# A two-layer attention kernel on eight cores: another order of loading and of bias work at its start

**Trace summary.** The page is one execution under the profiler, slowest core; times in us unless marked ns, Lnnn a source line. Parts: engine busy times, 40 slices in busy tenths (PEclk is TensorE's granted clock), DMA queues, the critical chain, the costliest instruction groups (busy, mean ns, idle before and its releaser), DMA issues.

```text
span 520.7 us, 13358 instructions; the slowest of 8 cores (511.7 to 520.7 us)
## 1 busy us (share of the span) xinstructions
PE 449.6 (86%) x4598; PEld 412.3 (79%) x4598; DVE 412.5 (79%) x1277; ACT 403.3 (77%) x934; POOL 200.8 (39%) x293
## 2 busy tenths in 40 slices
PE   3786888799999899999989978888899989998757
PEld 3676777689988889989979867777789978977747
DVE  1556989997997997997886999999977998797212
ACT  2425968889988779879978888988799898979323
POOL 1244211455355346254355364414342534521410
PEclk9996957799999999999999999999899999999959
DMA  5574853223221121123022142231301221300000
GB/s 136 189 149 116 185 141 81 63 59 86 64 72 47 39 59 38 47 59 82 7 61 63 32 118 67 71 84 50 95 22 42 59 65 45 94 27 3 21 0 20
DMA packets 56003, 35.90 MB, mean 69 GB/s; under 512 B 6016, under 2 KB 52096, under 8 KB 55936
## 3 DMA queue, kind: packets, MB, share of 16 engines
q1 hardware_dynamic: 51760, 27.44, 21.0%
q10 hardware_dynamic: 4176, 7.60, 5.4%
HBM read 13.53 MB, written 1.05 MB: 28 GB/s over the span
## 4 chain that ended last, share of the span: by engine, by line
PE 55%; DVE 23%; ACT 8%; issue 6%; SPq 3%; DMA 3%; POOL 2%; ACTq 0%; DVEq 0%; PEldq 0%; POOLq 0%
PE PT L1014 11%; PE T L972 10%; PE T L974 8%; PE T L973 8%; PE SC L1003 5%; DVE PL L802 5%; PE AV L1030 5%; DVE PR L783 4%; ACT PR L638 3%; PE T L1050 3%; PE T L952 2%; DVE bn L813 2%; DVE rest L853 2%; DVE WL L759 2%; DMA smalls<-small 1%
## 5 line engine op out<-in xcount | busy, mean ns | idle before, releaser
L802 DVE TENSOR_TENSOR PL<-PT,PH 128x512 f16<-128x512 f32 (+1 forms) x208 | 131.4, 642 | 23.2 <-ACT PH L625 22.6
L625 ACT ACTIVATE PH<-PT 128x512 f16<-128x512 f32 (+1 forms) x208 | 115.5, 565 | 30.2 <-PE PT L1014 26.4
L1014 PE MATMUL PT<-ident,PR 128*128 128x128 f32 x768 | 125.3, 286 | 14.9 <-ACT PR L638 9.4
L638 ACT ACTIVATE PR<-PR,nmax 128x256 f32<-128x256 f32 (+1 forms) x288 | 120.7, 480 | 7.3 <-DVE nmax L783 5.7
L1014 PEld LDWEIGHTS PT<-ident,PR 128*128 128x128 f32 x768 | 88.9, 146 | 24.3 <-ACT PR L638 16.9
L1003 PE MATMUL SC<-KS,QS 96*128 96x256 bf16 (+1 forms) x416 | 78.9, 278 | 7.7 <-ACT PR L638 2.5
L972 PE MATMUL T<-XH,WH 128*128 128x256 f32 x232 | 74.7, 322 | 6.4 <-DVE XL L822 4.1
L1030 PE MATMUL AV<-V,PH 128*128 128x49 bf16 x768 | 66.5, 188 | 4.2 <-DVE PL L802 3.0
L576 POOL TENSOR_TENSOR hl<-hf,hh 128x512 fp32r<-128x512 f32 x32 | 41.1, 1286 | 72.1 <-ACT hh L713 71.8
L973 PE MATMUL T<-XL,WH 128*128 128x256 f32 x232 | 67.9, 293 | 0.0
L974 PE MATMUL T<-XH,WL 128*128 128x256 f32 x232 | 67.7, 292 | 0.0
(11 more groups left out here) (133 smaller groups left out, 1057.6 us busy)
## 6 DMA issues: line engine op xcount, KB each, us to landing
QS<-parts SPq DMA_DIRECT2D x156, 64.0 KB, 2.7
KS<-parts SPq DMA_DIRECT2D x156, 64.0 KB, 2.6
X<-weights ACTq DMA_DIRECT2D x17, 256.0 KB, 3.7
ctx_tok<-ctx_in SPq DMA_DIRECT2D x9, 256.0 KB, 3.0
spare<-weights ACTq DMA_DIRECT2D x6, 256.0 KB, 4.6
hf<-weights ACTq DMA_DIRECT2D x6, 256.0 KB, 2.8
X<-x SPq DMA_DIRECT2D x5, 256.0 KB, 3.7
mask_add<-mask SPq DMA_DIRECT2D x5, 256.0 KB, 3.9
```

What stands on the lines that cost most here:

```text
L625: act.activation(PH[j % RING_T][:, blocks(a), :], PT[j % 2][:, blocks(a), :], ACT.Copy).then_inc(sem("p_high"), 1)
L638: ins = act.activation(probs, scored, ACT.Exp, bias=nmax[:, j % RING_P, qt:qt + 1], scale=-1.0)
L802: dve.tensor_tensor(PL[j % RING_T][:, at, :], PT[j % 2][:, at, :], PH[j % RING_T][:, at, :], ALU.subtract).then_inc(sem("p_low"), 1)
L1014: ins = pe.transpose(PT[j % 2][:, block_of(kc, qt), :], PR[:, j % RING_P, qt, kc * P:(kc + 1) * P], ident[:, :])
```

**Starting point.**

| what | value |
|---|---|
| time, median of 3 | 522.24 us (521.83 to 522.83) |
| time of the profiled execution | 522.5 us |
| its span, slowest core (spans of all: 511.7 to 520.7) | 520.7 us |
| PE / DVE / ACT / POOL busy | 449.6 / 412.5 / 403.3 / 200.8 us |
| transfers, mean | 35.90 MB, 69 GB/s |

**Task.**

```python
# layer 0
t = norm(x, g1, be1)
x = x + attn(t, mask, Wq, bq, Wk, bk, Wv, bv) @ Wo.T + bo
x = x + ctx @ Wg.T + bg
x = x + relu(norm(x, g2, be2) @ W1.T + b1) @ W2.T + b2
# layer 1
x = x + block_sparse_causal_attn(norm(x, n1_g, n1_b), qkv_w, router) @ sa_out_w.T + sa_out_b
x = x + cross_attn(norm(x, n2_g, n2_b), ctx, ca_in_w, ca_in_b) @ ca_out_w.T + ca_out_b
x = x + relu(norm(x, n3_g, n3_b) @ ff_w1.T + ff_b1) @ ff_w2.T + ff_b2
```

**Change tried.**

- The small values (biases, gains, shifts) are the first transfer of SyncE's queue; the first sequence is the second.
- The bias rows are loaded on one partition (5 KB and 1 KB instead of 640 KB and 128 KB). TensorE spreads each over 128 partitions by a product with a row of ones; rows 1 and 4, which have no value bias, get such a product of their own. VectorE copies the result from PSUM, where it added to the loaded row before.
- The bias work of VectorE is a step of its own (y) with its own place in the order, apart from the low half (u). The copies of gains (g) are a step too, and the constants of GpSimd (p).
- The key parts of the first sequence are sent by ScalarE's queue; the query parts, and all later keys, stay on SyncE's.
- The order strings of all five engines are new; a staging tile now is free when its start product, too, is done.

```diff
-START_PRODUCTS = [n for n in UNITS if n in NORM_OF or n in ROW_OF]
+PLAIN_ROWS = {"row1": 1, "row4": 4}
+START_PRODUCTS = [n for n in UNITS if n in NORM_OF or n in ROW_OF] + list(PLAIN_ROWS)
+BIAS_STEPS = [n for n in UNITS if n in SP_OF or n == "v2"] + list(PLAIN_ROWS)
...
     "tensor": (
-        "uuuubbbuubububbubussbsbstsutbststabatusbatatbusustaasatsuatstaustassaatstsuttasastuaastttsaasasatbts"
+        "uubbbuububbububusbsstsbtastustsabsbtsuatatsstaatbasatsbsaatsutuatstussatsaautatstsuatuaastasustuastu"
...
     "vector": (
-        "unuutubuuuububunuutmmuumbmlmlmmlublluuullummbuusmmlmluslmulmlmuumlmlsmlmululmlusunmmllmsmlmtttmllbml"
+        "ngyutunyuuybyubyyuuybuyutmmmuulmmulbyymlmlbulmmluusmlmlumsllmybmulylumumlyysmlmuulmlymlulsmuyyulmmyu"
...
+        gate_row = sb("gate_row", [1, D])
+        one_row = sb("one_row", [1, P])
...
                     sp.dma_start(QS[r][at, :, :], parts[c][:, pq, 0, :]).then_inc(sem(f"stack{r}"), 16)
-                    sp.dma_start(KS[r][at, :, :], parts[c][:, pk, 1, :]).then_inc(sem(f"stack{r}"), 16)
+                    if g:
+                        sp.dma_start(KS[r][at, :, :], parts[c][:, pk, 1, :]).then_inc(sem(f"stack{r}"), 16)
...
+            sp.dma_start(smalls[:, :], small).then_inc(sem("small_loaded"), 16)
             load_x(0)
-            sp.dma_start(smalls[:, :], small).then_inc(sem("small_loaded"), 16)
-            sp.wait_ge(*loaded(1))
-            sp.dma_start(R[:, :, :], rows[:, 0:5, :]).then_inc(sem("rows_loaded"), 16)
-            sp.dma_start(bg_row, rows[:, 5, :]).then_inc(sem("bg_loaded"), 16)
+            sp.dma_start(R[0:1, :, :], rows[0:1, 0:5, :]).then_inc(sem("rows_loaded"), 16)
+            sp.dma_start(gate_row[:, :], rows[0:1, 5, :]).then_inc(sem("rows_loaded"), 16)
...
+            def stack_keys(g, c):
+                act.wait_ge(sem("qk_low"), 2 * g + c + 1)
+                r = ring(g, c)
+                for slot, pk in enumerate(KSLOTS):
+                    act.dma_start(KS[r][slot * HD:(slot + 1) * HD, :, :],
+                                  parts[c][:, pk, 1, :]).then_inc(sem(f"stack{r}"), 16)
...
-            def split_low(u, n):
+            def bias_step(u):
...
+                elif u[0] != "v":
+                    r = (ROW_OF | PLAIN_ROWS)[u]
+                    dve.tensor_copy(R[:, r, :], T[p % 2][:, 0, :]).then_inc(last, 1)
...
                 else:
-                    pe.wait_ge(sem("bv_spread"), int(u[1]) + 1)
-                    for kc in range(KC):
-                        ins = pe.matmul(T[p % 2][:, 0, :], bv_spread[:, kc, 0:P], in_stage(n)[:, kc, :],
-                                        start=(kc == 0), stop=(kc == KC - 1))
+                    pe.wait_ge(sem("rows_loaded"), 32)
+                    r = (ROW_OF | PLAIN_ROWS)[u]
+                    ins = pe.matmul(T[p % 2][:, 0, :], one_row[:, :], R[0:1, r, :], start=True, stop=u in PLAIN_ROWS)
+                    if r == 0:
+                        pe.matmul(T[p % 2][:, 0, :], one_row[:, :], gate_row[:, :], start=False, stop=False)
+                    if u in ROW_OF:
+                        n = U[u]
+                        pe.wait_ge(*loaded(n))
+                        pe.wait_ge(sem("bias_read"), count(BIAS_STEPS, "v" + u[1]))
+                        for kc in range(KC):
+                            ins = pe.matmul(T[p % 2][:, 0, :], bv_spread[:, kc, 0:P], in_stage(n)[:, kc, :],
+                                            start=False, stop=(kc == KC - 1))
```

More of the change, by code:

```diff
@@ new lines @@
+        "uastsatftsatsabasftbbffffbbstbbftatsaaftftsasfasaffsfftaffstfasffbstftftaafffstfatbsbatsfsfffattaasb"
+        "bstsfabsbatstaffsatbfftssafftffbffasatfftassbtbfffbfstafabfsbsttfafafftasbstbatatsafbbtasfsfbasftsaf"
+        "tffatfsftfsfffatfsfsabafafttffastbtsafsffaafststbbstabftsabaffssbtftafbtfasstftfaasfftsafftfassttfaa"
+        "sfatsffsttaasbtsfaastfbbstffasttsaffastabstbtaasfssttasafftbaastffatsfftfastsffstfafftbsaastabfstast"
+        "ffftsaaafbstbtsfasafbbtatbtastsbsaatsatbsabsstaftbbaststafsttsasaftbsabtastabstsatabatsbasttsbatsats"
@@ L120 @@
+        "aatsbfstabtsfataasftsatbsatstbatssabatsatbstsabatsatsstatbsaasbtfstasbtbtsaasfatfatsatsttasbafstsffs"
+        "atabsfaftasbtfstfaatfsfaatsfftssftfasttsbafatsafftasftasfstbbstafftsabtaabastsabtstastsbatsaatbtsfba"
+        "atsfsftbbsatsatbasftsbtaasaftftsaffstafsftsfafatffsaftfsstafftstsaaftsffaatstafsfsttasastfatsaatffst"
+        "asftftsfftaafsaftftffaffaafaffffffffffffffffffffff"
     ),
     "scalar": (
-        "wuuwwuntuwuwbuwuuwwwbubwuwuwnuwtwuueubwhweehehehbehweuuuhwhwbuuwuwewweheuhehuwheehuewuhheueewhuehhuh"
@@ L123 @@
[L123 to L127, removed]
@@ L128 @@
-        "eehheehtehhehheehehnhetehefghehfeghhfgfgtntfgffggfg"
+        "wuunwwtuuwbwuwbunwukubwwutuwkeehuuheuwbweehhwebehuhwuehewuhweehwhebuuehwheuhuwuhwweheewehuhwueheuhwe"
+        "uwwuhhueuehueheehhntettebhehebnhbtehhehfgehfgeehfghenefhghehethtethbehehehbnehetehhbnfgethfegehfhgeh"
+        "efegbhentethhtebehhhehebnhhetnbehfegthefgehhfhgeefeghehhttehhbeeehehbnhetnbehfthgheeehfghhefheeghefh"
+        "geheheehehbthtehehbehheeehehbnheethnhefghetehhfgeehhfgehefheghebhheeethhebheebhhntheehtehheebethheeh"
@@ L129 @@
+        "hehhbeeehnbheehthehnhebeehehehehebhtehhehehehbehehtehethehehebheheheehbehhtehbehheehehenehthehtnfthe"
+        "gehehfehehgeehfeghehehfgehhebehehtehbehehehbhenhtehehethehhetbehheebhehnetheheehfhgbefheghefehgehfhe"
+        "gehehehtehhehehenhetehhefghehefghheefhghfgtntfgffggfg"
     ),
     "vector": (
-        "unuutubuuuububunuutmmuumbmlmlmmlublluuullummbuusmmlmluslmulmlmuumlmlsmlmululmlusunmmllmsmlmtttmllbml"
-        "fsnnlbmlmmltbmlmllmmslmlmtlsmlmlmlmlfsmllmttllbmsmfnlmlnbmltnlmmmbsmlltbmllmbsmllmmbfttltlmslmmbflml"
@@ new lines @@
+        "llumyumlsyumnylmllmsutttmmblfnbnmlltmlslmlbmlmmlsmlmlmllftmltstmlmblmfnnmlbslmmltmlnblmmsltmbmllmblm"
+        "smlbtfmtlltmmbllsfnmmllnbmsltmblmlltmmlmslmllmsfmlltmtmlblmsfmnnlbmlmltmblmtslmllmlmmlmsllmmlmlslmfm"
+        "lmlmbtsltmllmbmmllfmnslmnmllbmtllsmmllmmlsmltlmmlmmsllmlmlfmblstlmbmlfnnbllmsmtlmltmlmmslbmmltlmlmlm"
+        "lsmbflnlmmbslmltlmlmlmsmbmllmlmsmlbltmllmslmfmlmlblmltmsmltmllmmlsmlblmlmsmlmblmtlmlbmlmsflnmllmnmlt"
+        "slmtmlmltmlslmlmlmmlsmlmllmmmlslbmflmltmlbmlfmslnlmbmsllmtmllmtlsmlmltbmmlflnmblsmmltlmmlslmmblmllms"
@@ L138 @@
+        "lmmlmlmlmslmlftmllmfnmslmllmtmsllmmlmllmslllsftfntfffff"
     ),
     "gpsimd": (
-        "nbrbknkbbboboornorkobnnborrfbffoofkobnonbnfbrffookfbonbonrforbffofobnnbrobffofforobnrbnofboffrfobonr"
-        "bobrnooborbobonboorobbobonnbofbofofofrrbobonboronbboofrbfoffonoofffofornr"
+        "pnnbkbbbbopokboonorokbnrbnfrrfoobffobnnbrpkorfbnffkofobornnobrbffffoobnnrofbfrrobfofoobnobnbofforffo"
+        "bbonbonrobboonrrbobobooboobnonobfbfororffboonbrobornbobrfobfoffonofrfooffonr"
     ),
     "sync": (
-        "xmmkkkkxxcmkmckwxckkmckkkckkkckckkkkckkckkkksksss"
+        "xmmkkkkxxcmkcwkcxmkmkckkkkckkckkkkckckkkckkskksss"
@@ L400, in free_to_use @@
             elif bank < 2:
-                eng.wait_ge(sem("start_read"), len(START_PRODUCTS))
+                eng.wait_ge(sem("bias_read"), len(BIAS_STEPS))
         def bank(name, stage_name, b):
@@ L462, in load_x @@
                     sp.wait_ge(sem("w_low"), STAGED[b])
+                    sp.wait_ge(sem("start_product"), len(START_PRODUCTS))
                 sp.dma_start(X[b][:, :, :], x_v[b]).then_inc(sem(f"x_loaded{b}"), 16)
@@ L515, in _ @@
             pool.memset(ident[:, :], 0.0).then_inc(sem("pool_zeroed"), 1)
-            pool.memset(sparse[:, :, :], 0.0).then_inc(sem("pool_zeroed"), 1)
             pool.memset(mhalf[:, :], -0.5).then_inc(sem("pool_zeroed"), 1)
-            for n in range(2):
-                pool.memset(V[n][:, :, :, 3 * HD:VC], 1.0).then_inc(sem("ones_set"), 1)
+            pool.memset(one_row[:, :], 1.0).then_inc(sem("pool_zeroed"), 1)
             pool.wait_ge(sem("pool_zeroed"), 3)
@@ L522, in _, with constants @@
                                pattern=[[-1, P]], channel_multiplier=1).then_inc(sem("ident_ready"), 1)
[L524 to L527, removed]
+            def constants(n):
+                if n < 2:
+                    pool.memset(V[n][:, :, :, 3 * HD:VC], 1.0).then_inc(sem("ones_set"), 1)
+                    return
+                pool.memset(sparse[:, :, :], 0.0).then_inc(sem("pool_zeroed"), 1)
+                pool.wait_ge(sem("pool_zeroed"), 4)
+                for t in range(TT):
+                    pool.affine_select(out=sparse[:, t, :], in_=sparse[:, t, :], compare_op=ALU.is_ge,
+                                       fill=FUTURE, base=P * t, pattern=[[-1, S]],
+                                       channel_multiplier=1).then_inc(sem("causal_ready"), 1)
             def piece(name, k, b):
@@ L550, in piece @@
                     pool.wait_ge(sem("xhat_made"), count(NORMS, (f"norm{n}", k, b)))
-                    if n in ROW_NORM.values():
```

(65 more changed lines are left out.)

18 lines of the change are left out of this document (removed).

**Estimate beforehand.** The prediction took the kernel as bound by latency at the start, later by engines. Two gains of 4 us bring the first scores about 8 us sooner, of which 5 us are kept: 517 us, range 511 to 523.

**After the run.** Slower: a run takes 2.5% more time than it did.

The changed kernel takes 534.94 us (median of 4 runs, 533.89 to 537.24) against 522.13 us before: 12.8 us slower, ratio 1.0249, 95% interval 1.0214 to 1.0285. The profiled execution is the slowest of the four (537.24 us); its slowest core spans 535.4 us (all: 523.9 to 535.4).

What follows compares the result with a forecast made beforehand.

Steps and rivals of the forecast that it cites:

- Small values landing in about half the time: Kernel start: small values, landing at 8.86 us after a 7.64 us transfer, land in about half that time; worth 4 us.
- Bias steps set apart bringing another 4 us: Before the first scores: frees most of TensorE's 5.89 us idle wait for the second sequence's xhat; another 4 us.
- Six products with ones: TensorE: six added float32 products at 0.41 us each, about 2.5 us, mostly in its idle time.
- The keys moved to another queue: SyncE's queue: nearly 4 us less of key issues, counted as nothing since all twelve were issued 12 us before the scores.
- 5 of the 8 us lasting to the end: After the first scores: VectorE's full stretch and TensorE's unshrinking work eat part of the 8 us gain; 5 us kept.
- The strongest other way: VectorE's full stretch, 70 to 100 us: gain drowns wholly, added 2.5 us show, 525 us; chance of slower 0.15.

**Why the prediction was wrong.**

The main cause is the new fixed order of the engines' steps. With the order of before put back, the keys on SyncE's queue and the sequence loads no longer waiting for the products of the two rows without a value bias, the change ran in 522.8 us, ratio 1.0001 (0.9976 to 1.0025) to the kernel before; with the new order and the keys on SyncE's queue in 530.9 us; with both as changed in 534.9 us. So of the 12.8 us the order makes 8.2, the sending of the first keys by ScalarE 4.0, and all the rest of the change (small values first, single rows, products with ones, bias steps as steps of their own) about half a microsecond, which is within the measurement. The place of the bias steps, set apart from the low halves, belongs to the order. The looser wait of the loads was not tried without the order of before; a kernel with the new order in which the third sequence's load did not wait took 536.1 us, so without the wait nothing came back there.

- Small values landing in about half the time, worth 4 us: right up to the first sequence. They landed in 3.0 instead of 7.64 us, and the first sequence's moments (mean and variance) began at 8.32 instead of 12.31 us. With the order of before, this and the rest of the change together brought nothing at the end (522.8 against 522.3 us).
- Bias steps set apart bringing another 4 us, the first scores 8 us sooner: wrong size. The wait of 5.89 us on TensorE went, but the first scores came only 4.2 us sooner (41.80 instead of 46.01 us). So the second 4 us hardly came. The room was filled: from 20 to 40 us TensorE was busy 18.56 of 20 us, before 15.71, and 4.50 us of that were the new products with ones.
- Six products with ones, 2.5 us at 0.41 us each: wrong size. Each is two instructions of 0.63 us (median), twelve in all. As instructions overlap, they kept TensorE busy for 6.6 us (4.50 us from 20 to 40 us, 2.07 us for the last four). The price was taken from a product of weight halves, which lie in fp32r tiles and take one instruction. A row of plain float32 tiles stood in the trace, the spread product: 2.04 us for four instructions, also 0.63 us for each by itself. With the order of before the products with ones cost nothing at the end. The spread product before, and the products with ones after (nanoseconds, least, median and most):

```profile
L957 PE MATMUL T<-hf,o_tok x4: 634/634/765, 15.0 to 16.4; 128*128 128x256 f32 x4
```

```profile
L981 PE MATMUL T<-R,one_row x10: 629/629/791, 20.6 to 102.1; 1*128 1x256 f32 x10
```

- The keys moved to another queue counted as nothing, since SyncE had issued all twelve parts 12 us before the scores: wrong, since only the queue that gets rid of the issues was priced, and only the first twelve of the first sequence's 24 query and key parts were looked at (before, the rest went out from 46.59 us on). On ScalarE the second six key issues took 4.07 us in front of the first exponentials, which began at 45.50 us; with the keys on SyncE they began at 42.95 us. Taking the keys off ScalarE brought 4.0 us at the end; with the build of the third sequence also moved ahead it brought 1.0 us (540.8 to 539.8 us). On this the Trainium skill, "DMA: Bandwidth & Descriptors", section "Issuing engines are not separate DMA queues", says that starting transfers on several engines at once saves only the sequencer's time for starting them. The runs agree: the issue time left SyncE and was put on ScalarE, where exponentials waited behind it.
- 5 of the 8 us lasting to the end: this is the step that failed, with its direction. It took the work behind the start as given ("doesn't shrink") and let only the gain wear off, and it put the new order of that work at nothing without a reason. But the new strings also move work, and that cost 8.2 us. With the spans cut at VectorE's sums that close the 16th, 32nd and 52nd of the 208 heads, the changed kernel was 1.2 us ahead up to head 16, then it lost 9.1 us in heads 16 to 31 and 6.6 us in heads 32 to 51 (38.0 to 47.1 us and 52.7 to 59.3 us); on the slowest cores nothing changed after head 52.
- The strongest other way, the gain drowning in VectorE's full stretch, 525 us: the side was right, and the size and the engine were not. In heads 16 to 31 VectorE was busy 37.0 of 47.1 us (32.4 of 38.0 us before), a smaller share; the fullest engine was TensorE, busy 41.0 us.

How the order does it is read from the traces and was not undone singly. Up to head 16 TensorE was idle for 26.6 of 93.1 us before (93.1 less 66.52 busy), so work there is cheap. The new order lets heads start with less of the weights prepared: some 98 of the 120 start-product instructions are done by head 16 where all were before, and 34 of 44 instructions of VectorE's low halves where 43 were. What is left runs in heads 16 to 31, where TensorE had idled 2.5 of 38.0 us.

In heads 16 to 31 the loss is not a matter of more instructions (371, before 369). A part of it goes along with the clock: the mean granted clock there is 0.82 of the 2.4 GHz in place of 0.91. In the kernel with the order of before and the keys on SyncE's queue this stretch took 38.6 us on a core with 0.93 and 41.4 us on one with 0.85. Two cores at nearly the same clock show what is left without it (the columns are length, busy time and instructions of PE, PEld, DVE, ACT and POOL, granted clock, DMA share, GB/s). First the order of before, then the new order, both with the keys on SyncE's queue:

```profile
89.90:130.70 40.80, 38.17 (x373) 34.68 (x374) 33.26 (x114) 33.24 (x73) 20.32 (x29) 0.87 0.22 61
```

```profile
85.90:129.60 43.70, 38.93 (x372) 33.97 (x372) 37.11 (x127) 33.81 (x76) 18.96 (x27) 0.88 0.27 71
```

The new order is 2.9 us longer here, and 2.1 us of that are more idle time of TensorE. Of its 4.8 us idle 3.8 us were ended by VectorE; in the order of before it was 1.2 of 2.6 us. Whether the lower clock on the other cores comes from the new order is not shown.

Heads 32 to 51 got 43 more TensorE instructions (571 instead of 528); products with the weights' high halves alone went from 141 (30.04 us) to 164 (34.42 us). Here the clock is no rival: two cores at full clock took 52.0 us with the order of before and 57.4 us with the new one, and TensorE was busy for 49.13 and 53.98 us of these:

```profile
130.70:182.70 52.00, 49.13 (x528) 45.98 (x528) 46.90 (x158) 43.49 (x96) 22.77 (x31) 1.00 0.24 59
```

```profile
132.50:189.90 57.40, 53.98 (x570) 50.90 (x569) 49.06 (x166) 46.51 (x104) 29.31 (x40) 1.00 0.25 66
```

The last stretch has 23 instructions fewer than before, and on the slowest cores it is as long as before (271.9 us). In heads 32 to 51, then, work was put where TensorE has little time to spare.

Busy time is no exact measure of that: TensorE's went from 449.6 to 468.4 us in the profiled cores, with twelve instructions more. The Trainium skill, "Perfetto Trace Analysis", section "Identifying the Most-Contended Engine", warns that matmul busy time is not a good measure of how close a kernel is to the roofline, as matmuls are pipelined. In line with that, busy time in heads 16 to 31 rose by 5.6 us with two instructions more, at a lower clock; so lengths, counts and clock are read together here.

One tempting explanation fell. The third sequence is loaded 20 us later (102.84 instead of 82.92 us), because its tile stages weights. Put into the kernel before, such a delay alone made 533.9 us; taking it out of the changed kernel brought nothing (536.1 us), because the moments of that sequence stood behind low halves in VectorE's order and began at 105.50 us, in the changed kernel at 105.86 us.

Open: which moves within the order cost the 8.2 us, and how much of it is the clock. Moving the build of that sequence ahead gave 540.8 us (keys on ScalarE), moving the weight steps behind the first head ahead gave 543.1 us (keys on SyncE). In both TensorE idled longer elsewhere (8.2 us in heads 16 to 31; 27.3 us up to head 16, where it was 20.9 us without the move), so neither clears or convicts its group. That heads 32 to 51 stayed at 58.9 us with the weights prepared early says that this part, some 6 us over the 52.7 us of before, lies elsewhere than in the weight steps.

**What to carry to other kernels.**

- With fixed orders on in-order engines, a change that rewrites the order is a change of the whole schedule. Cut the trace at events (the n-th head) and not at times, and ask for each stretch which engine has slack: work moved out of a stretch with slack into one without can cost more than the start gains, as it did here (with the keys on SyncE's queue the new order gained 5.7 us up to head 16 and lost 13.8 us from there to head 52). Read the granted clock of each stretch beside it.
- A transfer moved to another engine's queue costs that engine its issue time at that point of its order; price the engine that gets the issues, not only the one that loses them.
- A delay that is enough to make a loss in one kernel need not be the cause of it in another: add it to the one and take it out of the other before believing it.

**What was not expected of the hardware.**

- A product with a row of ones on one partition (1 x 128 by 1 x 256, float32) took two instructions of 0.63 us (629 ns median), as much for each as the spread product over 128 partitions (634 ns); four in a row took 2.07 us, and the four of the spread product 2.04 us.
- Transfers that had only 1 and 5 KB to bring in place of 128 and 640 KB did not shorten the kernel: with the order of before it took 522.8 us against 522.3 us.
